# Twenty-six semaphore increments at the head of VectorE's program

## What was changed

After the `memset`, and before the first phase, VectorE adds one to `passed` 26 times.

```diff
@@ -39,6 +39,7 @@
 FGW = 96
 TAIL_LAG = 3
 LOOK = 2
+FETCH_PAD = 26
 X2_RING, MIX_RING = 8, 4
@@ -1004,6 +1005,9 @@
         def _(dve):
             nc.vector.memset(KT[96:98], -MSCALE).then_inc(k_rows, 1)
 
+            for _ in range(FETCH_PAD):
+                held(dve)
+
             def place():
 
                 dve.wait_ge(w_in, 16 * N_W)
```

## The program it belongs to

```python
def reference(x, adj, ...):                       # x (16, 512, 128), adj (16, 512, 512)
    x = x + gnn(layernorm(x), adj, ...)
    x = x + ffn(layernorm(x), ...)
    return x

# gnn
h = x @ W_msg
messages = (adj.T @ h) / max(deg, 1)
out = relu(x @ W_upd + messages + bias)

# ffn, for each head n, each expert e
sx = x @ hl_w[n].T + hl_b[n]
scores = (sx @ wq[n, e].T) @ (sx @ wk[n].T).T * d ** 0.5 + causal
qkv = softmax(scores) @ (sx @ wv[n].T)            # zero where sx == 0
gs = softmax(gate of the four experts)
hn = layernorm(sum_e gs[e] * qkv[e] + resid)
hx = layernorm(fc2(relu(fc1(hn))) + hn)
out = hx * softmax(hx @ fgate_w.T)                # over the heads
```

## The kernel as it stood

| what | value |
|---|---|
| median of 3 runs | 1317.49 us (1315.43 to 1317.74) |
| the profiled execution's own time | 1316.02 us |
| its span in the trace | 1314.1 us |
| TensorE (PE) busy | 1148.7 us, 87% |
| VectorE (DVE) busy | 917.9 us, 70% |
| ScalarE (ACT) busy | 684.8 us, 52% |
| GpSimd (POOL) busy | 593.5 us, 45% |
| chain that ended last, by engine | PE 58%, DVE 18%, issue 10%, ACT 6% |
| first statistics of VectorE | start at 3.69 us, idle 0.62 us before, ended by the load of x |

### Its profile

How to read it: one execution, slowest core, us unless ns; L and a number is a source line. 1 busy time by engine, 2 the same in 40 slices (tenths; PEclk the granted TensorE clock), 3 DMA queues, 4 the chain that set the end, 5 groups by cost and what they waited for, 6 DMA issues and landing times.

```text
span 1314.1 us, 30555 instructions
## 1 busy us (share of the span) xinstructions
PE 1148.7 (87%) x9584; PEld 659.4 (50%) x9584; DVE 917.9 (70%) x2045; ACT 684.8 (52%) x1458; POOL 593.5 (45%) x476
## 2 busy tenths in 40 slices
PE   3789898998989989899998989999898999998823
PEld 2446464554545455454545545454554645554412
DVE  3466667776767767676776767777676777777575
ACT  2246565655555555555555555555555656564411
POOL 2012342645463554546355454635545464555421
PEclk8689999999998999899998999989998999999955
DMA  3342323232313323331332333133232313231000
GB/s 103 90 119 72 102 80 104 77 92 83 103 46 100 81 77 91 82 104 44 99 84 77 91 81 104 45 97 86 78 92 79 103 46 88 68 81 27 17 17 16
DMA packets 81944, 102.78 MB, mean 78 GB/s; under 512 B 11700, under 2 KB 61364, under 8 KB 81844
## 3 DMA queue, kind: packets, MB, share of 16 engines
q1 hardware_dynamic: 81844, 101.72, 27.5%
HBM read 63.41 MB, written 23.07 MB: 66 GB/s over the span
## 4 chain that ended last, share of the span: by engine, by line
PE 58%; DVE 18%; issue 10%; ACT 6%; DVEq 1%; POOL 1%; POOLq 0%; ACTq 0%
PE O L713 8%; PE MX L683 7%; PE ST L698 7%; PE SH L749 6%; PE SH L720 4%; PE SH L794 4%; PE SH L766 3%; PE SH L761 3%; PE MX L687 3%; PE ST L701 3%; PE SH L741 2%; ACT xn L957 2%; DVE mx L1043 2%; PE SH L783 2%; ACT PT L891 2%
## 5 line engine op out<-in xcount | busy, mean ns | idle before, releaser
L1043 DVE TENSOR_REDUCE mx<-MX 128x1 f32<-128x384 f32 (+3 forms) x704 | 435.8, 637 | 174.1 <-PE MX L687 127.7
L891 ACT ACTIVATE PT<-ST 128x512 f32<-128x512 f32 (+1 forms) x704 | 360.8, 556 | 102.5 <-PE ST L701 101.1
L562 POOL TENSOR_TENSOR psum<-PT 128x768 f32<-128x768 f32 x128 | 229.6, 1814 | 196.5 <-ACT PT L891 190.2
L683 PE MATMUL MX<-KT,QT 96*128 96x512 f16 (+3 forms) x1024 | 261.5, 309 | 4.9 <-DVE mx L1043 3.8
L698 PE MATMUL ST<-QT,KT 98*128 98x512 f16 (+1 forms) x704 | 243.2, 373 | 16.2 <-ACT PT L891 14.9
L713 PE MATMUL O<-PT,V 128*32 128x512 f32 (+3 forms) x2048 | 182.2, 445 | 16.2 <-ACT PT L891 15.9
L687 PE MATMUL MX<-maskneg,identb 128*128 128x128 bf16 (+2 forms) x704 | 175.9, 250 | 0.0
L701 PE MATMUL ST<-masknegT,identb 128*128 128x128 bf16 (+2 forms) x704 | 174.8, 248 | 0.0
L683 PEld LDWEIGHTS MX<-KT,QT 96*128 96x128 f16 x1024 | 94.1, 100 | 148.6 <-issue 62.4
L623 POOL TENSOR_TENSOR trs<-tvs,mhalf 128x16 f32<-128x16 f32 x30 | 87.2, 2908 | 147.0 <-DVE tvs L1196 147.0
L623 POOL TENSOR_TENSOR rs<-ve,mhalf 128x4 f32<-128x4 f32 x32 | 32.5, 1016 | 246.4 <-DVE ve L1056 246.4
(11 more groups left out here) (179 smaller groups left out, 1690.9 us busy)
## 6 DMA issues: line engine op xcount, KB each, us to landing
QT<-q_scratch SPq DMA_DIRECT2D x128, 256.0 KB, 3.8
adj_i<-adj SPq DMA_DIRECT2D x16, 1024.0 KB, 6.6
q_scratch<-qhi SPq DMA_DIRECT2D x64, 128.0 KB
q_scratch<-qlo SPq DMA_DIRECT2D x64, 128.0 KB
mrep<-nonzero_scratch SPq DMA_DIRECT2D x64, 128.0 KB
xin<-x SPq DMA_DIRECT2D x16, 256.0 KB, 2.9
x2ring<-x SPq DMA_DIRECT2D x16, 256.0 KB, 2.5
KT<-khi SPq DMA_DIRECT2D x128, 32.0 KB, 3.1
```

Source lines behind the costliest of these rows:

```text
L562: pool.tensor_tensor(psum[:, e0:e0 + ne], first, second, ALU.add).then_inc(added, 1)
L683: nc.tensor.matmul(MX[:, mx_bank(n, pos), i * w:i * w + w], QT[0:96, n, e0 + i, P * c:P * c + P], KT[0:96, n, 0:w], start=(i == 0), stop=F ...
L891: nc.scalar.activation(PT[:, n % 2, a:a + ne * w], ST[:, (11 * n + c) % 2, 0:ne * w], ACT.Exp, scale=SCALE).then_inc(exp_done, 1)
L1043: nc.vector.tensor_reduce(mx[:, n % 2, e0:e0 + ne, c], tile, AX.X, ALU.max).then_inc(mx_free, 1)
```

## A guess before measuring

The prediction took VectorE to bound the kernel at the seam where its loop jumps back. Saving 0.7 us at each of ten jumps, 7 us, took 1317.5 us to 1310 us, range 1302 to 1317 us.

## On the chip

The edit saved 3.5% of the run time.

The kernel takes 1270.6 us (median of 4 runs, 1269.27 to 1271.26) against 1316.46 us of the kernel before beside it: a ratio of 0.9651, 95% interval 0.9635 to 0.9668, so 3.5% faster. The span of the profiled execution fell from 1314.1 to 1268.7 us, by 45.4 us.

The account below looks back on a forecast made before the run.

Parts of the forecast that it names:

- The two pauses are fetches of code, one per jump.: VectorE at the loop's jump back: pauses of 32.0 and 14.9 us, ten each, read as code not there yet.
- The loop begins near the end of a block, and 26 carry it past the limit.: VectorE's loop start: twenty-six more instructions ahead should put the jump's target at or past the block limit.
- The count: Between the jump's target and the layer-norm statistics on VectorE: some two dozen instructions, waits and register arithmetic included.
- The first pause stays, the second goes.: VectorE at each jump: the pause before the first maximum (32.0 us) remains, that before the statistics (14.9 us) disappears.
- The second pause is worth 0.7 us a jump, 7 us in all.: Pause before the statistics: about half of its 14.9 us counts, 0.7 us times ten jumps, 7 us saved.
- The reason: After the jump, TensorE waits only 0.34 us for xn, so much of VectorE's gain meets a busy TensorE.
- The increments cost about a microsecond at the start.: Kernel start on VectorE: the added increments cost about a microsecond, part of it hidden by the input's load.
- The other side, a cut elsewhere that makes 1322 us.: VectorE's loop: limit cuts elsewhere, new pause about 0.5 us per jump on the path, 1322 us; chance of slower 0.10.

Follow-up runs that it names:

- run 1268: Not a run number: the run is 128 increments in place of 26, estimated at 1268 to 1275 us if blocks hold 256 instructions; measured 1322.64 us.

## Afterwards

### Why the prediction was wrong

The main cause of the measured gain is that VectorE's loop of 284 instructions is no longer fetched again at each of its ten jumps. Before the change it stood in the code so that every turn (one pass through the loop) fetched five packets of 8.2 KB. Shifted by 26 instructions it needs none: 71 fetched packets became 21, and two pauses went, one before the first maximum of a turn (32.0 us in ten) and one before the layer-norm statistics (14.9 us in ten). Ten turns became 44.7 us shorter, of the 45.4 us by which the profiled span fell. That it is the place was shown by shifting it further. With 12, 26 and 106 increments nothing is fetched at the jumps and a turn takes 72.3 to 72.4 us. With 128 and 256 the same two pauses are back on the same instructions and a turn takes 76.7 to 76.8 us.

- **The two pauses are fetches of code, one per jump.** Right. The trace shows ten of each, and around one jump one packet of code each about the first pause, the second pause and soon after.
- **The loop begins near the end of a block, and 26 carry it past the limit.** Right. Twelve are enough, as the place of the second pause, 10 or 11 instructions behind the jump's target, had it. The count was off: the first statistics are the twelfth instruction of the loop, not some two dozen behind its start, which left the step as it was.
- **"The first pause stays, the second goes."** This is the step that failed. I took the jump's fetch for a price of every jump. The runs showed that it is a price of where the loop stands: with 12, 26 or 106 increments no code is fetched at the jumps, and the first maximum waits only about 0.6 us, for TensorE. With 242 increments the first pause alone is left, and ten turns take 758.19 us against 723.03: the first pause was worth 35.2 us, 3.52 us a turn, and that was missing from the sum.
- **The second pause is worth 0.7 us a jump, 7 us in all.** Nearly right. With 242 increments, without it, ten turns are 9.6 us shorter than before (758.19 against 767.75 us). The reason held too: TensorE ended late without it, and at one jump VectorE waited 0.73 us for TensorE. That TensorE is then at half clock, after waiting about 3.5 us, was not in the prediction. The size goes with it: where its granted clock behind the jump was 0.79, a turn was 75.4 to 75.8 us, and where it was 0.57, 76.8 and 77.0 us, so that nothing was gained there.
- **The increments cost about a microsecond at the start.** An increment takes 0.095 us, so 26 are 2.5 us. They run while VectorE's `memset` (1.76 us) and the load of `x` are under way, and the first statistics start at 3.75 us against 3.69: nothing was lost. With 128 the statistics started at 13.21 us, and the kernel took 6 us more than before the change.
- **The other side, a cut elsewhere that makes 1322 us.** It didn't come with 26, but it exists: 128 increments make 1322.64 us.

What could have said it ahead of the run: the queue of instruction fetches carried 71 packets, and one turn had five of them, so ten turns make 50 of the 71. Five in a turn are more than the two that two pauses suggest. A whole loop fetched again is a question of whether it fits, and then the first pause goes with the second.

The Trainium skill (Runtime: NRT & Kernel Launch, section Instruction fetch mechanics) says that a taken branch whose target isn't in the window of code at hand forces a fetch before execution goes on; the trace agrees where the loop was fetched again, with 3.2 us each. It also gives the window as two blocks of 16 KiB, 256 instructions each. By that, 128 increments would have been a good place, by my estimate ahead of that run 1268 to 1275 us; measured were 1322.64 us and 8.2 KB a packet, so the measurement decides for smaller blocks on VectorE. (Queue 8 does bring 0.48 MB in 29 packets, about 16.6 KB each, and as many after the change as before.)

The length of a block is shown: with 256 increments at the start, one packet of 8.2 KB came for every 128 of them. How many blocks are kept is argued, not shown. A shift by 128 that restores everything, and the change between 106 increments (kept) and 242 (fetched again), fit a loop that is kept when it touches three blocks and not when it touches four. Five packets for a loop that touches four fit a fetch that runs one block ahead, and a memory that keeps four.

### What to carry to other kernels

When an engine's list of waits has "issue" rows whose count is that of a loop's jumps, look at the instruction queue's packets per turn before costing them: if they cover the loop's whole code, ask whether the loop can fit by standing elsewhere, and then put all of its pauses into the sum, the one at the jump too. Count the engine's instructions in the built program, with waits and register arithmetic, since a dozen more or fewer ahead of the loop can undo the place, as any later edit of that code may. Pad where the engine waits anyway, with as few instructions as reach the good place; beyond that each one here cost 0.095 us.

### What the runs showed of the hardware

- A jump whose target was fetched again cost VectorE 3.1 to 3.4 us, and the next block about another 1.5 us (14.9 us in ten) if it was reached within 10 or 11 instructions; with 24 or 25 instructions between, that second pause was gone.
- The fetches came one at a time, 8.2 KB or 128 instructions each. Windows of two microseconds in one turn of the kernel before have one packet in each of 618 to 620, 622 to 624, 624 to 626, 628 to 630 and 658 to 660 us.
- TensorE's granted clock fell to 0.50 after a wait of about 3.5 us on VectorE, with both pauses and with the first alone, and stayed at 1.00 at the jumps of the kernel after, where that wait is 0.93 us. A pause on another engine cost more than its own length here: a first pause of 3.2 us was worth 3.52 us a turn, although without it VectorE waits 0.59 us for TensorE at the same place. That the clock makes the difference is argued from the turns with 242 increments, which were longer by over a microsecond where more of the stretch was at half clock.
- A semaphore increment took VectorE 0.095 us (12.21 us for 128).
